# Cross-attention with image tokens: queries for the image scores reused, image keys and values from four columns

**Profile.** One profiled execution on the slowest core, in us unless ns is written; L12 is line 12 of the kernel. 1 busy time (PEld: TensorE's weight loads), 2 busy tenths in 40 slices (PEclk: granted clock), 3 DMA queues, 4 the chain that ended last, 5 costly groups with the idle time before them and its releaser, 6 DMA issues.

```text
span 146.1 us, 3213 instructions; the slowest of 8 cores (144.6 to 146.1 us)
## 1 busy us (share of the span) xinstructions
PE 138.3 (95%) x1291; PEld 107.9 (74%) x1291; DVE 94.4 (65%) x177; ACT 88.7 (61%) x178; POOL 52.9 (36%) x61
## 2 busy tenths in 40 slices
PE   7889979999999899999999999999999999999982
PEld 7686657775777577787787787877877888888761
DVE  0025796599786888976785876867777745062652
ACT  3033659980396696876767868849849763740240
POOL 5714793542005061161341530720711610618110
PEclk9999999999999999999999999999999999999999
DMA  4899611066600000000000000000000000000000
GB/s 86 159 269 311 232 35 27 5 168 171 170 0 2 4 0 0 4 2 0 4 0 0 4 0 0 0 4 0 0 4 0 2 4 0 0 4 0 0 2 22
DMA packets 5693, 6.22 MB, mean 43 GB/s; under 512 B 1427, under 2 KB 5086, under 8 KB 5678
## 3 DMA queue, kind: packets, MB, share of 16 engines
q1 hardware_dynamic: 5150, 5.57, 14.2%
q10 hardware_dynamic: 528, 0.44, 1.4%
HBM read 4.55 MB, written 0.08 MB: 32 GB/s over the span
## 4 chain that ended last, share of the span: by engine, by line
PE 77%; DVE 11%; DMA 5%; ACT 3%; issue 2%; SPq 0%; DVEq 0%
PE val_ps L1037 22%; PE val_ps L1038 19%; PE val_ps L1040 18%; DMA cT_raw<-in_ctxT 5%; DVE mx L735 5%; PE sc_ps L1005 4%; PE val_ps L894 3%; PE max_ps L971 3%; DVE p_lo L313 2%; PE sc_ps L894 2%; PE max_ps L914 1%; ACT aug L565 1%; DVE aug L660 1%; DVE k_stack L676 1%; PE val_ps L980 1%
## 5 line engine op out<-in xcount | busy, mean ns | idle before, releaser
L1037 PE MATMUL val_ps<-aug,p_hi 128*128 128x269 f16 (+1 forms) x260 | 71.8, 279 | 0.6 <-DVE p_lo L313 0.5
L1038 PE MATMUL val_ps<-aug,p_hi 128*128 128x269 f16 (+1 forms) x260 | 71.4, 278 | 0.0
L1040 PE MATMUL val_ps<-aug,p_lo 128*128 128x269 f16 x240 | 66.7, 278 | 0.0
L585 ACT ACTIVATE p<-sc_ps 128x1024 f32<-128x1024 f32 (+1 forms) x40 | 34.8, 870 | 15.3 <-PE sc_ps L1005 15.3
L735 DVE TENSOR_REDUCE mx<-max_ps 128x2 f32<-128x1024 f32 (+2 forms) x30 | 33.9, 1131 | 13.6 <-PE max_ps L971 8.7
L587 ACT ACTIVATE p_hi<-sc_ps 128x1024 f16<-128x1024 f32 (+1 forms) x40 | 34.8, 870 | 0.0
L319 POOL COPY aug<-v_parts 128x208 f16<-128x208 f16 (+2 forms) x21 | 11.5, 549 | 60.7 <-PE val_ps L1038 60.7
L1037 PEld LDWEIGHTS val_ps<-aug,p_hi 128*128 128x128 f16 (+1 forms) x260 | 25.3, 97 | 7.9 <-issue 1.0
L1038 PEld LDWEIGHTS val_ps<-aug,p_hi 128*128 128x128 f16 (+1 forms) x260 | 25.5, 98 | 3.8
L1040 PEld LDWEIGHTS val_ps<-aug,p_lo 128*128 128x128 f16 x240 | 23.4, 98 | 4.2
L313 DVE TENSOR_TENSOR p_lo<-p,p_hi 128x1024 f16<-128x1024 f32 x20 | 24.5, 1225 | 2.4 <-ACT p_hi L587 2.1
(11 more groups left out here) (135 smaller groups left out, 138.2 us busy)
## 6 DMA issues: line engine op xcount, KB each, us to landing
c_rows<-in_ctx SPq DMA_DIRECT2D x3, 512.0 KB, 9.8
cT_raw<-in_ctxT SPq DMA_DIRECT2D x4, 208.0 KB, 7.0
k_stack<-k_hi SPq DMA_DIRECT2D x8, 103.8 KB, 2.4
cT_raw<-in_ctxT SPq DMA_DIRECT2D x1, 416.0 KB, 8.5
k_stack<-k_lo SPq DMA_DIRECT2D x4, 103.8 KB, 2.4
image_sb<-in_image SPq DMA_DIRECT2D x1, 400.5 KB, 3.9
cT_raw<-in_ctxT SPq DMA_DIRECT2D x1, 349.0 KB, 8.5
values_sb<-in_values SPq DMA_DIRECT2D x1, 228.0 KB, 9.0
```

Of the source, the lines that this page charges most:

```text
L585: nc.scalar.activation(p_32[0:n, :, s0:s0 + k, :].rearrange("p a s q -> p a (s q)"), src, ACT.Exp, bias=P_SHIFT, scale=S_SCALE)
L1037: nc.tensor.matmul(acc, hi, x_hi, start=(s == 0), stop=False)
L1038: last = nc.tensor.matmul(acc, hi, x_lo, start=False, stop=(s == NT - 1))
L1040: nc.tensor.matmul(acc, p_lo[:, par, a, s, :], x_hi, start=False, stop=False)
```

**Starting point.**

| what | before |
|---|---|
| time, median of 3 runs | 148.22 us (147.49 to 149.14) |
| profiled execution: its time, its span | 147.86 us, 146.1 us |
| spans of the eight cores | 144.6 to 146.1 us |
| TensorE busy | 138.3 us (95%) |
| VectorE, ScalarE, GpSimd busy | 94.4, 88.7, 52.9 us |
| chain that ended last | PE 77%, DVE 11%, DMA 5%, ACT 3% |

**Task.**

```python
q = heads(hidden_states @ W_q)
k_t, v_t = heads(text_ehs @ W_k), heads(text_ehs @ W_v)        # 1597 text rows
probs_t = softmax(q @ k_t.T * attn_scale);  text_out = probs_t @ v_t
k_ip, v_ip = heads(ip_ehs @ W_k_ip), heads(ip_ehs @ W_v_ip)    # 4 image rows
attn_scores = einsum('bhsd,bhnd->bhsn', q, k_ip) * attn_scale
sem = einsum('bhse,bne->bhsn', l2norm(probs_t @ text_ehs), l2norm(ip_ehs))
probs_ip = softmax(attn_scores + 0.5 * sem) * spatial_mask
out = (text_out + probs_ip @ v_ip) @ W_out + b_out + hidden_states
```

**Change tried.** The image scores take the queries already computed: GpSimd, after the value columns of the seventh and eighth heads, copies `q_stack[:, 0]` to float32 and sums the two parts of the others. Queries are no longer multiplied in the image block. Image keys and values are multiplied for the four image columns alone and then spread over the heads by a masked product on VectorE; the repeated columns are gone. The key weights come from the host with heads 0 to 3 stacked to 128 columns, and with a mask of 80 columns, in the image load, which grows by 272 columns of 4 bytes on each partition.

```diff
-        ip_keysT = sb("ip_keysT", [CG, MG, HG * IP], F32)
+        ip_keysT = sb("ip_keysT", [P, HEADS, IP], F32)
...
+            def whole_queries():
+                pool.wait_ge(pro_dve, max(DVE_AT["q", 0], DVE_AT["q", 1]))
+                nc.gpsimd.tensor_copy(q_whole[:, 0, :], q_stack[:, 0, :])
+                nc.gpsimd.tensor_tensor(q_whole[:, 1, :], q_part[0][:], q_part[1][:], ALU.add).then_inc(q_summed, 1)
...
                 values_of(2 * m + 1)
+                if m == 3:
+                    whole_queries()
...
-            def ip_copies():
-                for e in range(NE):
-                    last = nc.vector.tensor_copy(ip_rep[:, e, :].rearrange("p (h i) -> p h i", h=HEADS),
-                                                 ip_cols[:, e, :].unsqueeze(1).to_broadcast([P, HEADS, IP]))
-                last.then_inc(ip_dve, 1)
...
             def ip_blocks():
                 dve.wait_ge(ip_pe, 1)
                 dve.wait_ge(output_landed, 16)
-                nc.vector.tensor_copy(qT_sb[:], max_ps[0:CG, 0, 0:MG * S].rearrange("p (g s) -> p g s", g=MG))
-                nc.vector.tensor_tensor(ip_keysT[:], ..., ALU.mult)
-                nc.vector.tensor_tensor(ip_valuesT[:], ..., own_head_sb, ALU.mult).then_inc(ip_dve, 1)
+                for i, heads in enumerate((slice(0, QUAD), slice(QUAD, HEADS))):
+                    n = heads.stop - heads.start
+                    nc.vector.tensor_tensor(ip_keysT[:, heads, :], own_keys_sb.rearrange("p (h i) -> p h i", h=HEADS)[:, heads, :],
+                                            max_ps[:, 1, i * IP:(i + 1) * IP].unsqueeze(1).to_broadcast([P, n, IP]), ALU.mult)
+                for mg in range(MG):
+                    at = (2 + mg) * IP
+                    last = nc.vector.tensor_tensor(
+                        ip_valuesT[:, mg, :].rearrange("p (h i) -> p h i", h=HEADS),
+                        own_head_sb[:, mg, :].rearrange("p (h i) -> p h i", h=HEADS),
+                        max_ps[0:CG, 1, at:at + IP].unsqueeze(1).to_broadcast([CG, HEADS, IP]), ALU.mult)
+                last.then_inc(ip_dve, 1)
...
             def ip_products():
                 pe.wait_ge(max_free, (NCH + 1) * PAIRS)
-                pe.wait_ge(ip_dve, 1)
-                pe.wait_ge(output_landed, 16)
                 pe.wait_ge(image_landed, 16)
-                for mg in range(MG):
-                    for g in range(MG):
-                        nc.tensor.matmul(max_ps[0:CG, 0, mg * S:(mg + 1) * S], wq_plain[:, g, mg * CG:(mg + 1) * CG],
-                                         xT_sb[:, g, :], start=(g == 0), stop=(g == MG - 1))
-                for w, at, width in ((wkip_sb, 0, HG * IP), (wvip_sb, HEADS * IP, HEADS * IP)):
-                    ...
-                            last = nc.tensor.matmul(max_ps[0:CG, 1, at + mg * width:at + (mg + 1) * width],
-                                                    w[:, e, mg * CG:(mg + 1) * CG], ip_rep[:, e, heads],
-                                                    start=(e == 0), stop=(e == NE - 1))
+                for i in range(MG):
+                    for e in range(NE):
+                        nc.tensor.matmul(max_ps[:, 1, i * IP:(i + 1) * IP], wkip_sb[:, e, i * P:(i + 1) * P], ip_cols[:, e, :],
+                                         start=(e == 0), stop=(e == NE - 1))
+                for mg in range(MG):
+                    at = (2 + mg) * IP
+                    for e in range(NE):
+                        last = nc.tensor.matmul(max_ps[0:CG, 1, at:at + IP], wvip_sb[:, e, mg * CG:(mg + 1) * CG],
+                                                ip_cols[:, e, :], start=(e == 0), stop=(e == NE - 1))
                 last.then_inc(ip_pe, 1)
 
             def ip_scores_in():
-                pe.wait_ge(ip_dve, 2)
-                for mg in range(MG):
-                    last = nc.tensor.matmul(max_ps[:, 1, mg * HG * IP:(mg + 1) * HG * IP], qT_sb[:, mg, :],
-                                            ip_keysT[:, mg, :], start=True, stop=True)
+                pe.wait_ge(ip_dve, 1)
+                pe.wait_ge(q_summed, 1)
+                for i, heads in enumerate((slice(0, QUAD), slice(QUAD, HEADS))):
+                    last = nc.tensor.matmul(max_ps[:, 1, heads.start * IP:heads.stop * IP], q_whole[:, i, :],
+                                            ip_keysT[:, heads, :].rearrange("p h i -> p (h i)"), start=True, stop=True)
                 last.then_inc(ip_pe, 1)
```

More of the change, by code:

```diff
@@ L107, in xattn @@
         values_sb, wv_ip, ident32 = bundle("values_sb", values_in, (NE, C + IP), (1, P))
-        image_sb, wkip_sb, wvip_sb, x_sb, smask_sb = bundle("image_sb", image_in, (NE, C), (NE, C), (1, C), (1, 1))
+        image_sb, wkip_sb, wvip_sb, x_sb, smask_sb, own_keys_sb = bundle("image_sb", image_in, (NE, MG * P), (NE, C), (1, C), (1, 1),
+                                                                         (1, HEADS * IP))
         output_sb, wout_sb, own_head_sb = bundle("output_sb", output_in, (MG, C), (MG, HEADS * IP))
@@ L123, in xattn @@
         v_parts = sb("v_parts", [P, 2, NT, C + IP], F16)
-        qT_sb = sb("qT_sb", [CG, MG, S], F32)
+        q_whole = sb("q_whole", [P, MG, S], F32)
         q_part = [sb(f"q_{part}", [P, S], F16) for part in ("hi", "lo")]
         ip_sq = sb("ip_sq", [P, NE, IP], F32)
-        ip_rep = sb("ip_rep", [P, NE, HEADS * IP], F32)
         ip_n2 = sb("ip_n2", [P, IP], F32)
         ip_rn = sb("ip_rn", [P, IP], F32)
-        ip_keysT = sb("ip_keysT", [CG, MG, HG * IP], F32)
+        ip_keysT = sb("ip_keysT", [P, HEADS, IP], F32)
         ip_valuesT = sb("ip_valuesT", [CG, MG, HEADS * IP], F32)
@@ L192, in xattn @@
         short_half = sem("short_half")
-        ip_pe, ip_dve = sem("ip_pe"), sem("ip_dve")
+        ip_pe, ip_dve, q_summed = sem("ip_pe"), sem("ip_dve"), sem("q_summed")
         post_dve, post_pool, post_act, post_pe, y_out = (sem(n) for n in (
@@ L386, in step_work @@
             if m == PAIRS - 2:
-                work.extend([(0, 0, "copies"), (3, 0, "products"), (4, 0, "blocks"), (14, 0, "ips")])
+                work.extend([(3, 0, "products"), (4, 0, "blocks"), (14, 0, "ips")])
             if m == PAIRS - 1:
@@ L718, in ip_blocks @@
                 dve.wait_ge(output_landed, 16)
-                nc.vector.tensor_copy(qT_sb[:], max_ps[0:CG, 0, 0:MG * S].rearrange("p (g s) -> p g s", g=MG))
[L720 to L724, removed]
+                for i, heads in enumerate((slice(0, QUAD), slice(QUAD, HEADS))):
[9 more added lines that the diff above has]
+                last.then_inc(ip_dve, 1)
             def ip_scores_out():
                 dve.wait_ge(ip_pe, 2)
-                nc.vector.tensor_scalar(ip_scores[:].rearrange("p h i -> p (h i)"), max_ps[:, 1, 0:HEADS * IP], SOFT, None,
+                nc.vector.tensor_scalar(ip_scores[:].rearrange("p h i -> p (h i)"), max_ps[:, 1, 0:HEADS * IP], SOFT / Q_SCALE, None,
                                         ALU.mult).then_inc(ip_dve, 1)
@@ L852, in _ @@
                         continue
-                    {"max": chunk_max, "short": lambda n: chunk_max(n, SHORT), "parts": max_parts_out, "rows": max_to_rows, "lo": lo_part, "copies": ip_copies,
-                     "blocks": ip_blocks, "ips": ip_scores_out}.get(kind, lambda *_: None)(*args)
+                    {"max": chunk_max, "short": lambda n: chunk_max(n, SHORT), "parts": max_parts_out, "rows": max_to_rows, "lo": lo_part, "blocks": ip_blocks, "ips": ip_scores_out}.get(kind, lambda *_: None)(*args)
             dve.wait_ge(image_landed, 16)
@@ L933, in ip_products @@
-                for w, at, width in ((wkip_sb, 0, HG * IP), (wvip_sb, HEADS * IP, HEADS * IP)):
-                    for mg in range(MG):
-                        heads = slice(mg * HG * IP, (mg + 1) * HG * IP) if w is wkip_sb else slice(0, HEADS * IP)
-                        for e in range(NE):
-                            last = nc.tensor.matmul(max_ps[0:CG, 1, at + mg * width:at + (mg + 1) * width],
-                                                    w[:, e, mg * CG:(mg + 1) * CG], ip_rep[:, e, heads],
-                                                    start=(e == 0), stop=(e == NE - 1))
+                    at = (2 + mg) * IP
@@ L1167 @@
     output_in = np.concatenate([by_rows(L0_xattn_W_out, half_c), by_rows(own_head, half_c)], axis=1)
+    Wk_ip = np.asarray(L0_xattn_W_k_ip)
+    image_keys = np.concatenate([np.repeat(Wk_ip[:, :QUAD * DH], ROWS // DH, axis=1), Wk_ip[:, QUAD * DH:]], axis=1)
+    own_first = (np.arange(P)[:, None] // ROWS == np.arange(QUAD)[None, :]) & (kind % 2 == 0)[:, None]
+    own_main = np.arange(P)[:, None] // DH == np.arange(HEADS - QUAD)[None, :]
+    own_keys = np.repeat(np.concatenate([own_first, own_main], axis=1), IP, axis=1).astype(np.float32)
     ident = np.eye(P, dtype=np.float32)
@@ L1181 @@
                                      axis=1),
-            "image": np.concatenate([by_rows(L0_xattn_W_k_ip, P), by_rows(L0_xattn_W_v_ip, P), x[b, rows],
```

(3 more changed lines are left out.)

**Outcome.** Change in run time: -0.45%.

| what | before | after |
|---|---|---|
| time, median of 22 runs each | 147.72 us | 147.12 us |
| ratio to before | | 0.9955 (95% interval 0.9935 to 0.9975) |
| profiled execution: its time, its span | 147.86, 146.1 us | 147.09, 145.3 us |
| TensorE, VectorE, GpSimd busy | 138.3, 94.4, 52.9 us | 138.2, 93.9, 53.5 us |
| image block on TensorE (queries, keys, values) | 0.88 + 1.15 = 2.03 us | 0.79 + 0.57 = 1.36 us |

The kernel got faster by 0.45%, or 0.0045 x 147.72 = 0.66 us; the two medians differ by 0.60 us. The ratio is taken from the fast runs alone, the medians from all runs.

What follows compares the result with a forecast made beforehand. TensorE was taken to bound the kernel: queries gone, keys 0.74 and values 0.58 us make 1.32 against 2.03 us, so 148.2 - 0.7 = 147.5 us. Predicted 147.4 us, range 146.4 to 148.5.

Steps and rivals of the forecast that it cites:

- TensorE sets the pace, one for one: In the last two head pairs, work taken off TensorE's queue at 119 to 126 us shortens the run one for one.
- The queries go: minus 0.88 us: In the image block on TensorE, the eight query passes disappear, taking 0.88 us away.
- Four columns bring almost nothing, since each pass still loads its weights: Image keys and values keep sixteen passes, not shrinking with the columns; eight value passes at 0.07 us cost about 0.58 us.
- Key weights of 128 columns cost more: In the image block, eight key passes load 128 weight columns at 0.09 us each, about 0.74 us.
- The forecast block of 1.32 us: Image keys and values on TensorE together take 1.32 us against 2.03 us for the block before, 0.7 us less.
- The image scores, for which no change was forecast: Behind the image block on TensorE, the score passes still number four and stay at 0.37 us.
- Nothing on VectorE and GpSimd reaches the path: VectorE's changed work precedes 2.56 us idle; GpSimd's copy and sum, under 1 us, precede an idle stretch like 4.67 us.
- The way to a slower kernel: Image block passes go at 192 and 152 ns, block 2.75 us, run near 148.9 us; slower by over 1%: 0.05.
- The sum: The whole run loses the block's 0.7 us: about 148.2 - 0.7 = 147.5 us, a little under 1%.

**Why the prediction was right.**

The main cause of the gain: the query multiplication, 0.88 us, left TensorE's queue at a place where nothing else sets the pace. Wider key weights gave back 0.28 us of it, and moving four image columns in place of 40 and 80 brought another 0.07 us. The image block (the queries, keys and values for the image scores on TensorE) fell from 2.03 to 1.36 us; the stretch of the chain of waits from the score matmuls just ahead of the block to the last sum of the kernel fell from 25.22 to 24.60 us, within 0.01 us on every core; and the kernel went from 147.72 to 147.12 us (ratio 0.9955, 95% interval 0.9935 to 0.9975). With the query matmuls alone put back the kernel took 147.67 us, beside 147.33 us of the kernel before in the same series of runs, and that stretch was 0.87 us longer than in the changed kernel: no gain was left.

**TensorE sets the pace, one for one.** The prediction read this from a chain of value matmuls with one late wait of 0.38 us. It held: with 32 query passes (3.49 us) added to the changed kernel, the stretch grew by 3.48 us, and the run was 150.37 us.

**The queries go: minus 0.88 us.** The prediction took this from the chain. It held: put back alone they took 0.88 us again.

**Four columns bring almost nothing, since each pass still loads its weights.** The prediction gave the value passes 0.58 us, as before at 0.07 us each; they took 0.57 us. With 16, 64 and 80 moved columns restored and the queries still reused, the block was 1.43 us against 1.36 us and the stretch 0.04 us longer, but the loads followed each other as closely as with four columns. What the four columns brought lay at the ends of the block. The prediction had put it at nothing.

**Key weights of 128 columns cost more.** This is the term that was mis-sized. The prediction took 0.09 us a pass from the four score passes with such loads (0.37 / 4), hence 0.74 us for the keys in place of 0.58 us, 0.16 us more. With the key products on 80 of the 128 columns the key passes took 0.51 us in place of 0.79 us and the stretch 0.29 us less, so the width costs 0.28 us, nearly twice the forecast. The chain's 0.09 us is too low a price for a pass, as its pieces are cut at the ends of matmuls. The loads of those same score passes before,

```profile
125.34 0.53 PEld L945 LDWEIGHTS max_ps<-ip_keysT,qT_sb 80*128 80x128 f32 x4
```

start (0.53 - 0.19) / 3 = 0.11 us apart, like the 0.111 us of the key loads after, while loads of 80 columns start 0.071 us apart. The forecast block of 1.32 us came out as 1.36 us partly by luck: the 0.07 us of the moved columns made up for over half of this miss. The image scores, for which no change was forecast, went from 0.37 to 0.39 us. In the Trainium skill, the page "TensorE: Matmul & The Clock Gate", section "LDWEIGHTS (loading the stationary operand)", gives a load in ns as its number of columns divided by 1.2, whatever the rows. By that rule, as an estimate, 128 and 80 columns come to 107 and 67 ns. The trace agrees: the loads start 111 and 71 ns apart, and the two durations that it shows, 192 and 152 ns, differ by 40 ns for 48 columns, which is the rule's slope; but each shown duration is about 80 ns longer than the load's share of the queue.

**Nothing on VectorE and GpSimd reaches the path.** It held: GpSimd's new copy and sum took 0.29 and 0.42 us (under 1 us was forecast) and left 4.20 us of the idle time after them; VectorE waited 2.79 us for the block and 2.80 us for the scores behind it.

**The way to a slower kernel** was that small passes expose the whole load, 192 and 152 ns, for a block of 2.75 us. They do not: successive loads overlap and start 111 and 71 ns apart.

**The sum.** Forecast minus 0.7 us; measured minus 0.60 us between the medians, minus 0.66 us by the ratio, minus 0.62 us in the chain. The sum started from 148.22 us, the median of three runs; over 22 runs the kernel before stood at 147.72 us. So the start was 0.50 us too high and the gain about 0.1 us too large, and 148.2 - 0.7 = 147.5 us lay 0.4 us above the measured 147.12 us. The stated 147.4 us is 0.1 us below that sum, and the prediction gives no reason for it. It also calls 0.7 us a little under 1%; of 148.2 us it is 0.5%.

**What to carry to other kernels.**

On the engine that sets the pace, price a small matmul by the spacing of its weight loads, and neither by its moved columns nor by the shown duration of a load: to save time, take whole passes away or narrow the weights, and check that a new layout does not widen them (here 80 to 128 columns gave back 0.28 us of 0.88). Work that an earlier stage has already done in another layout is worth reusing even if an idle engine must convert it, as long as the conversion ends in that engine's idle time. A change of half a per cent is read best from one fixed stretch of the chain of waits on every core, which repeated within 0.02 us here, while starts ahead of it varied by over 1 us.

**What the runs showed of the hardware.**

- Float32 passes that each bring new weights started their loads 0.111 us apart with 128 weight columns and 0.071 us apart with 80. It made no difference to this whether 4 or 16 and 64 columns were moved with 128 weight columns, or 4 or 80 with 80.
- With 128 moved columns on 80 weight columns (the queries) a pass took 0.88 / 8 = 0.110 us, more than the 0.071 us of its load. The moved columns seem to count there; the only other difference is 80 rows in place of 128, and it was not tested apart.
- A load is shown as 192 or 152 ns but held up the queue for 111 or 71 ns, so the sum of the shown durations overstates such a block.
- The chain of waits gave the same eight passes 0.79 us where the starts of their loads give 0.89 us. A whole stretch is read well from the chain, the pace of a short group better from the starts of its loads.
